# Four strip tiles in two conv stages, and the input image laid out in runs of 8 KB

## What was changed

The host lays the input out as `[NB, B, C2, 2 * NB * SUB]`: block row, image, partition, and then the 2048 floats of that partition in one run of 8 KB. The statistics stage loads `src[n]` with the image as second index, so that a tile holds image after image, and its `bn_stats` read 512 neighbouring elements. The gram and value stages load a block row of one image with `by_batch=True`; the tile in SBUF holds the same elements in the same order as before. Both get `slots=4`: four sets of `full_high`, `full_low`, `left` and of the semaphores `next_high`, `next_low`, and `lead` is four strips. The gated stage keeps two. `SLOTS` turns into `self.slots` in all of `RowStream`.

```diff
@@ stats_phase
+            def load(n, k):
+                sp.dma_start(tiles[k][:, :].rearrange("p (b s) -> p b s", b=B), src[n].rearrange("b p s -> p b s"))\
+                  .then_inc(loaded[k], 16)
...
-                    sp.dma_start(tiles[k][:, :].rearrange("p (k s) -> p k s", s=B * SUB),
-                                 row_block(src, 2 * i + k)).then_inc(loaded[k], 16)
+                    load(2 * i + k, k)
...
-                        ins = stats_of(nc, tiles[k], stats, b, part, 2 * i + k)
+                        v = tiles[k][:, n * TILE // (4 * B):(n + 1) * TILE // (4 * B)]
+                        to = stats[:, b, bass.ds((2 * i + k) * 4 + part, 1), :].rearrange("p a s -> p (a s)")
+                        ins = nc.vector.bn_stats(to, v)
@@ RowStream
-    def __init__(self, nc, ph, src, scale, shift, per, plain=False, raws=2):
+    def __init__(self, nc, ph, src, scale, shift, per, plain=False, raws=2, by_batch=False, slots=2):
...
-        self.per, self.lead, self.plain, self.raws = per, SLOTS * per, plain, raws
+        self.per, self.lead, self.plain, self.raws = per, slots * per, plain, raws
...
-        s = self.src[hb][:, :, :, :, bass.ds(b, 1)].rearrange("wb hp wp c b s -> (wp c) (wb hp) (b s)")
+        if self.by_batch:
+            s = self.src[hb][bass.ds(b, 1)].rearrange("b p (k s) -> p (b k) s", s=SUB)
+        else:
+            s = self.src[hb][:, :, :, :, bass.ds(b, 1)].rearrange("wb hp wp c b s -> (wp c) (wb hp) (b s)")
...
-        self.nc.scalar.copy(self.full["high"][u % SLOTS][0:C2, :, :], rows).then_inc(self.rounded, 1)
+        self.nc.scalar.copy(self.full["high"][u % self.slots][0:C2, :, :], rows).then_inc(self.rounded, 1)
@@ gram_phase
-        rs = RowStream(nc, ph, src, scale, shift, NP)
+        rs = RowStream(nc, ph, src, scale, shift, NP, by_batch=True, slots=4)
@@ value_phase
-        rs = RowStream(nc, ph, src, scale, shift, NG, plain=True, raws=4)
+        rs = RowStream(nc, ph, src, scale, shift, NG, plain=True, raws=4, by_batch=True, slots=4)
@@ kernel
-    a["x"] = x.transpose(2, 5, 4, 7, 1, 0, 3, 6).reshape(NB, NB, 2, 2, C, B, SUB)
+    a["x"] = x.transpose(2, 0, 7, 1, 5, 4, 3, 6).reshape(NB, B, C2, 2 * NB * SUB)
```

More of the change, by code:

```diff
@@ L108, in _ @@
         def _(sp):
+            def load(n, k):
+                sp.dma_start(tiles[k][:, :].rearrange("p (b s) -> p b s", b=B), src[n].rearrange("b p s -> p b s"))\
+                  .then_inc(loaded[k], 16)
             for k in range(2):
-                sp.dma_start(tiles[k][:, :].rearrange("p (k s) -> p k s", s=B * SUB),
-                             row_block(src, k)).then_inc(loaded[k], 16)
+                load(k, k)
             with sp.Fori(1, NB // 2) as i:
@@ L767 @@
 class RowStream:
-    def __init__(self, nc, ph, src, scale, shift, per, plain=False, raws=2):
+    def __init__(self, nc, ph, src, scale, shift, per, plain=False, raws=2, by_batch=False, slots=2):
         self.nc, self.ph, self.src, self.scale, self.shift = nc, ph, src, scale, shift
-        self.per, self.lead, self.plain, self.raws = per, SLOTS * per, plain, raws
+        self.slots = slots
+        self.per, self.lead, self.plain, self.raws = per, slots * per, plain, raws
+        self.by_batch = by_batch
         self.rows = STRIP + 2 if plain else 2 * STRIP
@@ L788, in __init__ @@
         self.sums4 = None if plain else ph.sb("sums4", [C2, self.rows, PITCH])
-        self.full = {q: [ph.sb(f"full_{q}{k}", [128, self.rows, PITCH], F32R) for k in range(SLOTS)]
+        self.full = {q: [ph.sb(f"full_{q}{k}", [128, self.rows, PITCH], F32R) for k in range(self.slots)]
                      for q in ("high", "low")}
-        self.left = [ph.sb(f"left{k}", [128, self.rows, PITCH], F32R) for k in range(SLOTS)]
+        self.left = [ph.sb(f"left{k}", [128, self.rows, PITCH], F32R) for k in range(self.slots)]
         self.zero = ph.sb("zero", [C2, PITCH])
@@ L797, in __init__ @@
         self.rounded, self.rest = ph.sem("rounded"), ph.sem("rest")
-        self.next_high = [ph.sem(f"next_high{k}") for k in range(SLOTS)]
-        self.next_low = [ph.sem(f"next_low{k}") for k in range(SLOTS)]
+        self.next_high = [ph.sem(f"next_high{k}") for k in range(self.slots)]
+        self.next_low = [ph.sem(f"next_low{k}") for k in range(self.slots)]
         self.conved = ph.sem("conved")
@@ L834, in sync_batch @@
                 self.ph.hold(sp, made, AHEAD + NSTRIP * b + u + 1)
-                full = self.full[q][u % SLOTS][:, :, :].rearrange("p r j -> p (r j)").bitcast(F32)
-                left = self.left[u % SLOTS][:, :, :].rearrange("p r j -> p (r j)").bitcast(F32)
+                full = self.full[q][u % self.slots][:, :, :].rearrange("p r j -> p (r j)").bitcast(F32)
+                left = self.left[u % self.slots][:, :, :].rearrange("p r j -> p (r j)").bitcast(F32)
                 at = 0 if q == "high" else LEFT
-                sp.dma_start(full[C2:128, 0:n], full[0:128 - C2, 1:n + 1]).then_inc(done[u % SLOTS], 16)
-                sp.dma_start(left[at + C - (128 - C2):at + LEFT, 1:n + 1], full[C:C2, 0:n]).then_inc(done[u % SLOTS], 16)
-                sp.dma_start(left[at:at + C - (128 - C2), 0:n], full[128 - C2:C, 1:n + 1]).then_inc(done[u % SLOTS], 16)
+                sp.dma_start(full[C2:128, 0:n], full[0:128 - C2, 1:n + 1]).then_inc(done[u % self.slots], 16)
+                sp.dma_start(left[at + C - (128 - C2):at + LEFT, 1:n + 1], full[C:C2, 0:n]).then_inc(done[u % self.slots], 16)
+                sp.dma_start(left[at:at + C - (128 - C2), 0:n], full[128 - C2:C, 1:n + 1]).then_inc(done[u % self.slots], 16)
             if u % 2 == 0:
@@ L940, in pool_batch @@
                 self.ph.hold(pool, quiet, 2 * (NSTRIP * b + u) + 2)
-            g.tensor_tensor(self.full["low"][u % SLOTS][0:C2, :, :], rows,
-                            self.full["high"][u % SLOTS][0:C2, :, :], ALU.subtract).then_inc(self.rest, 1)
+            g.tensor_tensor(self.full["low"][u % self.slots][0:C2, :, :], rows,
+                            self.full["high"][u % self.slots][0:C2, :, :], ALU.subtract).then_inc(self.rest, 1)
     def wait_conved(self, eng, b, g):
@@ L948, in wait_high @@
     def wait_high(self, pe, b, u):
-        pe.wait_ge(self.next_high[u % SLOTS], 48 * (NSTRIP // SLOTS) * b + 48 * (u // SLOTS) + 48)
+        pe.wait_ge(self.next_high[u % self.slots], 48 * (NSTRIP // self.slots) * b + 48 * (u // self.slots) + 48)
     def wait_low(self, pe, b, u):
-        pe.wait_ge(self.next_low[u % SLOTS], 48 * (NSTRIP // SLOTS) * b + 48 * (u // SLOTS) + 48)
+        pe.wait_ge(self.next_low[u % self.slots], 48 * (NSTRIP // self.slots) * b + 48 * (u // self.slots) + 48)
     def passes(self, u, full_high, full_low, left_twice, left_low):
-        high, low, left = self.full["high"][u % SLOTS], self.full["low"][u % SLOTS], self.left[u % SLOTS]
+        high, low, left = self.full["high"][u % self.slots], self.full["low"][u % self.slots], self.left[u % self.slots]
         return ((high, full_high, 128), (high, full_low, 128), (low, full_high, 128),
```

## What the kernel has to compute

```python
x = x + _L0_conv_ref(_gn(x), qkv_w, dw_w, proj_w, temperature)
# _gn: 16 groups of channels, mean and variance over a group's 3 channels and all pixels
# _L0_conv_ref:
qkv = conv1x1(x, qkv_w)                      # 48 -> 144 channels
qkv = depthwise_conv3x3(qkv, dw_w)
q, k, v = split(qkv, 3, axis=1)              # each (b, 48, 65536)
q, k = l2_normalize(q), l2_normalize(k)      # over the pixels
attn = softmax(q @ k.T * temperature)        # 48 x 48 per image
out = conv1x1(attn @ v, proj_w)
```

## Where the time went without the edit

| | us |
|---|---|
| median of 3 runs | 11620.83 (11619.16 to 11628.11) |
| the profiled execution | 11619.18 |
| its span | 11617.4 |
| PE busy | 10347.6 (89%) |
| DVE busy | 7587.5 (65%) |
| POOL busy | 5467.0 (47%) |
| ACT busy | 3289.6 (28%) |

### Its profile

How to read it: one execution, slowest core, us unless ns; L and a number is a source line. 1 busy time by engine, 2 the same in 40 slices (tenths; PEclk the granted TensorE clock), 3 DMA queues, 4 the chain that set the end, 5 groups by cost and what they waited for, 6 DMA issues and landing times. The chain is left out here.

```text
span 11617.4 us, 229342 instructions
## 1 busy us (share of the span) xinstructions
PE 10347.6 (89%) x76604; PEld 9514.8 (82%) x76604; DVE 7587.5 (65%) x19436; ACT 3289.6 (28%) x3654; POOL 5467.0 (47%) x5025
## 2 busy tenths in 40 slices
PE   0899999788879998999979998999959899898989
PEld 0899999555569998998879998988859899898964
DVE  6444444322248886878878886876658788787864
ACT  0222222222222353014422451045543233222210
POOL 0666666233335554555545554554434444444410
PEclk9999999899999999999989999997779999999999
DMA  9888888799976567769956567789967777777779
GB/s 177 143 145 147 143 148 145 141 195 193 191 157 176 139 179 161 181 152 213 199 142 177 138 181 162 177 172 217 206 132 124 120 120 126 118 122 117 124 214 364
DMA packets 1987203, 1910.07 MB, mean 164 GB/s; under 512 B 1236650, under 2 KB 1876496, under 8 KB 1914256
## 3 DMA queue, kind: packets, MB, share of 16 engines
q1 hardware_dynamic: 1986448, 1900.86, 79.1%
HBM read 781.57 MB, written 578.81 MB: 117 GB/s over the span
## 5 line engine op out<-in xcount | busy, mean ns | idle before, releaser
L741 POOL TENSOR_TENSOR rl_wide<-rl_wide,rl_state 96x512 f32<-96x512 f32 x510 | 818.2, 1604 | 779.4 <-ACT rl_state L655 779.4
L273 PE MATMUL du_sum<-du_high,sw_down_high 96*96 96x256 f32 x6132 | 1081.7, 285 | 61.1 <-DVE du_high L335 33.6
L273 PE MATMUL du_sum<-du_low,sw_down_high 96*96 96x256 f32 x6132 | 1115.6, 290 | 0.1
L273 PE MATMUL du_sum<-du_high,sw_down_low 96*96 96x256 f32 x6132 | 1074.8, 284 | 0.0
L1471 PE MATMUL gf_four<-gf_full_high,l_w_hid_full_high 128*128 128x256 f32 x3072 | 895.3, 291 | 110.1 <-DMA gf_left<-gf_full_high 109.8
L1471 PE MATMUL gf_four<-gf_full_low,l_w_hid_full_high 128*128 128x256 f32 x3072 | 884.0, 288 | 81.9 <-DMA gf_left<-gf_full_low 81.9
L935 POOL TENSOR_TENSOR gf_sums<-gf_block 96x520 f32<-96x520 f32 x512 | 602.3, 1205 | 688.2 <-DVE gf_hid_a L1555 681.6
L941 POOL TENSOR_TENSOR gf_full_low<-gf_sums,gf_full_high 96x2080 fp32r<-96x2080 f32 x128 | 595.5, 4652 | 634.1 <-DVE gf_hid_a L1555 629.1
L273 PEld LDWEIGHTS du_sum<-du_high,sw_down_high 96*96 96x96 f32 x6132 | 828.2, 164 | 69.0 <-DVE du_high L335 35.4
L1471 PE MATMUL gf_four<-gf_full_high,l_w_hid_full_low 128*128 128x256 f32 x3072 | 882.1, 287 | 0.0
L1471 PE MATMUL gf_four<-gf_left,l_w_hid_left_twice 128*128 128x256 f32 x3072 | 881.2, 287 | 0.0
(11 more groups left out here) (219 smaller groups left out, 29990.3 us busy)
## 6 DMA issues: line engine op xcount, KB each, us to landing
du_wide<-x SPq DMA_DIRECT2D x32, 3072.0 KB, 17.0
up<-du_wide SPq DMA_DIRECT2D x32, 3072.0 KB, 20.9
rl_wide<-up SPq DMA_DIRECT2D x128, 768.0 KB, 16.1
rl_wide<-x SPq DMA_DIRECT2D x128, 768.0 KB, 16.7
x<-rl_wide SPq DMA_DIRECT2D x128, 768.0 KB, 13.4
down<-du_lines SPq DMA_DIRECT2D x28, 3072.0 KB, 23.7
du_lines<-down SPq DMA_DIRECT2D x28, 3072.0 KB, 16.4
right<-rl_lines SPq DMA_DIRECT2D x28, 3072.0 KB, 23.6
```

Of the source, the lines that this page charges most:

```text
L273: mm = self.nc.tensor.matmul(self.half_line(r, c), w[0:kk, k, :], x[0:kk, (r - 1) % RING, 2 * c:2 * c + 2, k:k + PAIRS], start=(n == 0 and ...
L741: nc.gpsimd.tensor_tensor(at, at, by_sub_block(row), ALU.add).then_inc(placed, 1)
```

## A guess before measuring

It took DMA loads to bound statistics, PE with strip waits gram, and a load-to-load loop value. Savings 78 + 116 + 172 = 366 us from 11619.2 gave 11253, adjusted by 1.6 to 11255 us; range 11185 to 11360.

## Timing with the edit

Change in run time: -1.3%.

The kernel runs in 11473.37 us (median, 11458.97 to 11500.95) against 11624.47 us beside it: a ratio of 0.9866, 95% interval 0.9851 to 0.988. That is 1.3% faster, where the prediction said 11255 us with 11185 to 11360 as its range. The direction held, the size did not: of the 366 us forecast, 151 came by the medians and 141 by the two profiled executions. The profiled execution after took 11477.84 us, its span is 11476.0.

The account below looks back on a forecast made before the run.

Parts of the forecast that it names:

- (a): Statistics stage: 8 KB runs speed the tile loads, the stage's bound, from 210 to 370 GB/s; 78 us saved.
- I take 370, nearest in size of packet: Statistics loads: the filter stage's 370 GB/s borrowed as the rate of 8 KB reads, so a tile moves in 8.5 us.
- (b): Gram stage: four slots remove nearly all PE waits for the shifted low strip; 116 us saved, between 95 and 125.
- the first block lands 2.4 us sooner: Gram stage: the first 768 KB load moves at 370 instead of 172 GB/s, landing 2.4 us sooner.
- (c): Value stage: 8 KB loads and four slots cut the time between loads from 17.65 to 15.0 us; 172 us saved.
- The loop: Value stage: load, normalize, round, low part, low shifts, next load set the turn, 17.65 us, falling to 15.3.
- at 370 it is 2.1: Value stage: a 768 KB load's transfer falls from 4.5 us at 172 GB/s to 2.1 us at 370.
- a relieved queue: Value stage: the queue ahead of the load shortens as the DMA is relieved; turn taken as 15.0 us, not 15.3.
- Four slots alone give here little: Value stage: four strip sets by themselves gain little and only hide the jitter.
- PE's 14.2 is the floor: Value stage: PE's 14.2 us per block of 16 rows is the least a turn can take.
- Only the slots pay: Rival: 8 KB reads run at 192 GB/s, loads gain nothing, gram gains 116 us; 11505 us in all; chance 0.05.
- The queue keeps the load late: Rival, value stage: shifts crowd together with more slots, so it gains 75 instead of 172 us; 11352 in all; chance 0.13.

Follow-up runs that it names:

- the fastest kernel: Changed kernel with value loads four block rows ahead in eight raw tiles and input statistics on 128-partition tiles: 11337.78 us, ratio 0.9746 to the kernel before.
- half load: Changed kernel whose value stage loads only the first half of each raw row, the rest constant: 11351.34 us, value stage 1002.6 us.
- the lead of 4: Changed kernel with value-stage loads four block rows ahead instead of two, in eight raw tiles instead of four: 11413.86 us, ratio 0.9814 to the kernel before.

## Looking back

### Why the prediction was right or wrong

**(a) Statistics: wrong, in the choice of the rate.** The step "I take 370, nearest in size of packet" failed: the loads ran at 212 to 218 GB/s, and 9 us came instead of 78. The low neighbour, `du_lines<-down` at 192 with a 96-partition tile, was close, and the sign of it stood in the rows: that tile and `st_tile` have 96 partitions. The filter stage's 8 KB reads that gave 370 go to 128. Packet size was compared, the shape on the SBUF side was not. The rest of the step is sound: its rule for a tile, half of landing and DVE pass together, gives (18.8 + 9.6) / 2 = 14.2 with the measured landing, and 14.4 was measured. At 340 GB/s on 128 partitions DVE's idle before a tile sinks (42.2 us in 16 waits in the fastest kernel, 96.7 after) and 93 us go. "DVE's idle is under 1 us" and "lands in about 11 us" were the tests set for it; they read 4.56 to 4.97 in the rows shown and 18.8.

**(b) Gram: right in mechanism and in total, with luck in two small terms.** 112.5 against 116, of which "the first block lands 2.4 us sooner" lies ahead of the stretch: PE starts 10.8 us earlier, 9.4 of it the statistics'. The waits went as told, fold waits stayed, and what was said of the margin (the producer's chain 11.76 us against PE's 12.3) shows in ACT waiting for PE 90 times. Slots alone give 109. The 8 KB loads were not needed here. The 83 us of waits came as 83.1 (87.7 to 4.6). Of the two terms behind them, the clock was put at 18 us and gave about 5: the lower level held 65 us of the stretch before and 55 after, and costs half of that. PE's busy time fell by 26 us in all, so the other 21 stand against the 12 for time hidden in the waits. One was too large, one too small, and the total hides it.

**(c) Value: wrong, in the size of one term, and with a rival's mechanism on top.** The loop is the right bound, and its arithmetic holds (half load: 1002.6 against 998.5). The step that failed is a term of its sum, the load's transfer: "at 370 it is 2.1" us; at 214 it is 0.786 / 214 = 3.7, after 4.6. That leaves 0.9 of 2.4 us a turn, 58 us instead of 154. Two slots with the layout got 1170.5 - 1131.2 = 39 of them. The 0.3 us more for a relieved queue (19 us) did not come. And the rival that shifts "crowd together with more slots" was right in kind: 26 us given back. By these, 96 for the rate, 19 for the queue, 19 that the shorter transfer did not give and 26 for the slots make 160, and 159 are missing; as the second 19 is a remainder, that the sum closes proves nothing. Why 39 came and not 58 isn't known. "Four slots alone give here little" was right without the layout (+1.4 us) and wrong with it. "PE's 14.2 is the floor" was not borne out: with the loop gone the stage took 1089 us, a turn of 17.0 (median), with the DMA engines full. Of the signs set for this stage, ACT's wait for `va_raw` should have been shorter and was longer (350 to 766 us), a load should have come every 15 us and came every 17.8; two signs of being wrong came true, a landing over 7 us (7.8) and 8 KB packets under 300 GB/s.

**The rivals.** "Only the slots pay" at 11505 lies nearest to the measured 11473. It named the rate, 8 KB reads at the 192 GB/s of the 96-partition row, though not the reason; it had a chance of 0.05. The row that spoke for it had the same direction, the same tile shape and long runs. "The queue keeps the load late", at 11352, named what happened to the landing, with the statistics still at 370 GB/s. The slower case didn't come: 212 to 214 GB/s is above the 158 at which it decided.

**The range** ended at 11360 since it took 370 GB/s into both its neighbours: each of the three likeliest cases rested on the same unmeasured price. One rate carried 78 + 154 of 366 us, and the bound below it that a row gave, 192 GB/s, stood in a rival rather than in the range.

### What to carry to other kernels

When a transfer's price is borrowed from another row, match the number of partitions on the SBUF side before the size of the packet: on 96 partitions runs of 8 KB instead of 1 KB bought 4%, and 128 partitions doubled the rate. More buffers move work earlier, its DMA too, which here cost the value stage 26 us; where a load in a loop is what the stage waits for, ask what will now be issued right behind it. And where several cases of a forecast rest on one borrowed price, the range has to reach what the other borrowable price gives.

### What the runs showed of the hardware

- 8 KB reads from HBM: 422 GB/s to 128 partitions; 214, 208 and 208 GB/s to 96, 64 and 32, at a DMA share of 101 to 102% each time. The store from 96 partitions, 8 KB runs: 323 GB/s while the share stood at 100%, 261 over the whole.
- To 96 partitions the length of the run matters little from 1 KB up: 210 GB/s with 1 KB, 218 with 8 KB, both from the time between tiles. With 256 B it is 172 over 5 us.
- The issue of a shift on SP takes 0.5 us, but can stand longer behind a store in runs of 256 B (7.52 us in the row shown, 57 over 2 us with the lead of 4, only 5 in the kernel after), and 3.0 us behind a load of such runs. Behind the same load in 8 KB runs it takes 0.51 us.
- The shifts from SBUF to SBUF, in packets of 5.2 KB, take over half of the DMA engines' time in the value stage (58% with the lead of 4).
- In the value stage after, the granted clock is 0.96 on average (0.98 before). Behind the stop of 10.18 us that ended at 2324 it was 0.51, that is the lower level of 1.2 GHz, and three matmuls took 1.59 us instead of 0.87 (the window's busy table, columns as in the first one):

```profile
2324.00:2328.50 4.50, 4.38 (x10) 2.68 (x11) 0.00 (x0) 0.00 (x0) 0.00 (x0) 0.51 1.00 226
```
